# SyncE makes one of an image's 72 gathers, row by row, ahead of the first half's store and the table's writes

### Which function is being tuned?

```python
x = x + _L0_conv_ref(_gn(x), L0_conv_conv_w, L0_conv_conv_b)
x = x + _L1_conv_ref(_gn(x), w_conv, w_p, b_p, w_m, b_m, w_ad, b_ad)

# _L0_conv_ref: xn = xf / max(norm, EPS); sim = relu(xn^T xn) ** 2; out = sim @ (conv_w xf + conv_b)

# _L1_conv_ref
offset = conv2d(x, w_p, b_p, STRIDE, 1)
ad_base = 1.0 - jax.nn.sigmoid(conv2d(x, w_ad, b_ad, STRIDE, 1))
p = p_0 + p_n + offset + ad * p_n
m = jax.nn.sigmoid(conv2d(x, w_m, b_m, STRIDE, 1))
...
fx, fy = (jnp.floor(px), jnp.floor(py))
...
idx = (qx.astype(jnp.int32) * Wp + qy.astype(jnp.int32)).reshape(b, -1)
out = jax.vmap(lambda xf, i: xf[:, i])(x_flat, idx)
...
x_off = g_lt[:, None] * gather(q_lt_x, q_lt_y) + g_rb[:, None] * gather(q_rb_x, q_rb_y) \
      + g_lb[:, None] * gather(q_lt_x, q_rb_y) + g_rt[:, None] * gather(q_rb_x, q_lt_y)
x_off = x_off * mm
return conv2d(x_off, w_conv, None, ks, 0)
```

### Which lines change?

The last gather of each image (group 17, member 3) is taken from GpSimd. TensorE transposes its 128 indices into one row, VectorE turns them into offsets in that row (`idx_row`), and SyncE loads them into registers, 16 at a time, and issues one DMA of 2 KB for each of the 128 partitions, into a buffer of its own, `patch_rows`. SyncE does so in four portions of 32 rows. The first stands ahead of the store of the image before, the second behind it, the third and fourth behind the load of an image and ahead of the store of this image's first half, which the table's writes follow. The first portion waits until the indices are ready and until all sums of the image before are made, since there is one `patch_rows`. GpSimd makes 71 gathers an image in place of 72.

```diff
+ROWS_AT_ONCE, LOADED = 32, 16
...
+        patch_rows = sb("patch_rows", [P, 4 * P])
+        idx_row = sb("idx_row", [1, P], U32)
...
+        def by_rows(g, j):
+            return (g, j) == (NG - 1, GROUP - 1)
+        def patches_of(g, j):
+            return patch_rows[:] if by_rows(g, j) else patch[:, g % RING, j, :]
...
+            def gather_rows(i, par, quarter):
+                if quarter == 0:
+                    sp.wait_ge(indices_ready, i + 1)
+                    sp.sem_inc(rows_admitted, 1)
+                    sp.wait_ge(table_ends, 16 * TABLE_ENDS)
+                    sp.wait_ge(table_written, TABLE_WRITES * (i + 1))
+                    sp.sem_inc(rows_admitted, 1)
+                    need(sp, partial_sums, 3 * GROUP * NG * i)
+                    sp.sem_inc(rows_admitted, 1)
+                numbers = tables[par].rearrange("(a r) c -> a (r c)", a=1)
+                for p0 in range(ROWS_AT_ONCE * quarter, ROWS_AT_ONCE * (quarter + 1), LOADED):
+                    _, rows = nc.values_load_multi_w_load_instructions(
+                        idx_row[0:1, p0:p0 + LOADED], engines=[mybir.EngineType.SP], min_val=0,
+                        max_val=2 * P * (FRONT + HP * WP), skip_runtime_bounds_check_because="positions are clipped")
+                    for p, row in enumerate(rows):
+                        sp.dma_start(patch_rows[p0 + p:p0 + p + 1, :],
+                                     numbers[:, bass.ds(row, 4 * P)]).then_inc(rows_gathered[quarter], 16)
...
             def body(i, par, stages, load):      # SyncE
+                if "C" in stages:
+                    gather_rows(i, par, 0)
                 if "D" in stages:
                     store(i - 1, 1)
+                if "C" in stages:
+                    gather_rows(i, par, 1)
                 if "A" in stages and load:
 
                     need(sp, x1_made, 2 * (i + 1) + 2)
                     sp.dma_start(x_in[:, 1 - par, :], x[bass.ds(i + 3, 1)].rearrange("a c p -> (a c) p")).then_inc(x_loaded[1 - par], 16)
                 if "C" in stages:
+                    gather_rows(i, par, 2)
+                    gather_rows(i, par, 3)
                     store(i, 0)
                 if "B" in stages:
...
                     for j in range(GROUP):       # GpSimd
+                        if by_rows(g, j):
+                            continue
...
-                act.wait_ge(gathered[g % RING], 16 * GROUP * (NG // RING * i + g // RING + 1))
+                act.wait_ge(gathered[g % RING], 16 * gathers_until(i, g))
+                if g == NG - 1:
+                    for arrived in rows_gathered:
+                        act.wait_ge(arrived, 16 * ROWS_AT_ONCE * (i + 1))
...
+            def row_indices(m):                  # VectorE, at (g, k) == (17, 7)
+                dve.wait_ge(indices_turned, m + 1)
+                for arrived in rows_gathered:
+                    need(dve, arrived, 16 * ROWS_AT_ONCE * m)
+                nc.vector.tensor_scalar(idx_row[:], small[0:1, 0:P], float(FRONT), 2.0 * P, ALU.add,
+                                        ALU.mult).then_inc(indices_ready, 1)
...
+            def turn_indices(m, rows_before):    # TensorE, at g == 16
+                pe.wait_ge(b_vector, after(B_VECTOR, "flat", m))
+                pe.wait_ge(row_copied, rows_before)
+                nc.tensor.transpose(small[0:1, 0:P], flat[:, NT - 1, TAPS - 1:TAPS], ident[:]).then_inc(indices_turned, 1)
```

More of the change, by code:

```diff
@@ L188, in program @@
         gathered = [sem(f"gathered{r}") for r in range(RING)]
+        rows_gathered = [sem(f"rows_gathered{k}") for k in range(P // ROWS_AT_ONCE)]
+        rows_admitted = sem("rows_admitted")
+        indices_turned, indices_ready = sem("indices_turned"), sem("indices_ready")
         first_products = sem("first_products")
@@ L200, in program @@
         FILLS = 5
+        TABLE_ENDS, TABLE_WRITES = 8, 96
         predT = small[:, 16:16 + 2 * P].rearrange("p (s q k) -> p s q k", s=2, q=4)
@@ L205, in by_chunk, with gathers_until @@
             return t.rearrange("p (q s) k -> p s q k", s=2)
+        def by_rows(g, j):
+            return (g, j) == (NG - 1, GROUP - 1)
+        def patches_of(g, j):
+            return patch_rows[:] if by_rows(g, j) else patch[:, g % RING, j, :]
+        def gathers_until(i, g):
+            return (2 * GROUP - 1) * i + GROUP * (g // RING + 1) - 1 if g % RING == RING - 1 and g > RING else \
+                (2 * GROUP - (g % RING == RING - 1)) * i + GROUP * (g // RING + 1)
         def schedule(engine, start, body, tail):
@@ L281, in tail @@
                 sp.wait_ge(stats_admitted, 2 * B)
+                sp.wait_ge(rows_admitted, 3 * B)
                 sp.wait_ge(groups_admitted, NG * B)
@@ L298, in body @@
                         pool.wait_ge(b_vector, after(B_VECTOR, "idx", i))
-                        pool.wait_ge(table_ends, 16 * 8)
-                        pool.wait_ge(table_written, 96 * (i + 1))
+                        pool.wait_ge(table_ends, 16 * TABLE_ENDS)
+                        pool.wait_ge(table_written, TABLE_WRITES * (i + 1))
                     need(pool, partial_sums, 3 * GROUP * (NG * i + g - RING + 1))
@@ L324, in first_product @@
                     col = (GROUP * (g // TAPS) + j) * TAPS + g % TAPS
-                    last = nc.scalar.activation(partial[:, g % 2, j, :], patch[:, g % RING, j, 0:P], ACT.Copy,
+                    last = nc.scalar.activation(partial[:, g % 2, j, :], patches_of(g, j)[:, 0:P], ACT.Copy,
                                                 scale=weight[:, par, 0, col:col + 1])
@@ L672, in start @@
                     positions(0, 0, k)
+                row_indices(0)
                 scale_mix(1, 0)
@@ L692, in slot @@
                 if "B" in stages:
+                    if (g, k) == (17, 7):
+                        row_indices(m)
                     if (g, k) == (4, 10):
@@ L730, in body @@
                                 out=summed[:, g % SUMS, j, :] if c == 3 else partial[:, g % 2, j, :],
-                                in0=patch[:, g % RING, j, CORNER_AT[c] * P:(CORNER_AT[c] + 1) * P],
+                                in0=patches_of(g, j)[:, CORNER_AT[c] * P:(CORNER_AT[c] + 1) * P],
                                 scalar=weight[:, par, c, col:col + 1], in1=partial[:, g % 2, j, :],
@@ L828, in sums @@
                         need(pe, row_copied, 2 * n)
+                        need(pe, indices_ready, n - 1)
                         group_sum(2, mv[:, 1, 0:1], norm_tensor)
@@ L919, in start @@
                         pe.wait_ge(b_vector, after(B_VECTOR, "p0", 0))
+                        turn_indices(0, 2)
+                    if g == FIRST_UNIT + 5:
+                        pe.wait_ge(indices_ready, 1)
                     slot(-1, 1, g, "A")
@@ L947, in slot @@
                         turn_prediction()
+                    if g == 16:
+                        turn_indices(m, 2 * m + (4 if "A" in stages else 2))
                 if "A" in stages:
```

### What did one profiled run look like?

How to read it: one execution, slowest core, us unless ns; L and a number is a source line. 1 busy time by engine, 2 the same in 40 slices (tenths; PEclk the granted TensorE clock), 3 DMA queues, 4 the chain that set the end, 5 groups by cost and what they waited for, 6 DMA issues and landing times.

```text
span 2980.9 us, 52587 instructions
## 1 busy us (share of the span) xinstructions
PE 2497.1 (84%) x10246; PEld 1230.4 (41%) x10246; DVE 2244.3 (75%) x8933; ACT 1871.7 (63%) x4482; POOL 2190.6 (73%) x2311
## 2 busy tenths in 40 slices
PE   8888888888888888888888888888888888888765
PEld 4444344444344443444434444443444443444322
DVE  2687777787777777777877777877777777778776
ACT  4666666666666666666666666666666666666533
POOL 0777777777777777777777777777777777777776
PEclk9999999999999999999999999999999999999865
DMA  1777777777777777777777777777777777777776
GB/s 55 216 237 240 236 238 240 227 234 234 238 239 243 219 241 235 238 240 238 224 240 236 238 242 231 232 236 238 240 241 222 241 234 239 242 242 213 235 234 183
DMA packets 285929, 683.04 MB, mean 229 GB/s; under 512 B 42965, under 2 KB 125670, under 8 KB 285670
## 3 DMA queue, kind: packets, MB, share of 16 engines
q0 software_dynamic: 184320, 604.13, 66.8%
q1 hardware_dynamic: 101350, 76.66, 8.1%
HBM read 621.83 MB, written 58.79 MB: 228 GB/s over the span
## 4 chain that ended last, share of the span: by engine, by line
DMA 24%; POOL 22%; issue 17%; DVE 15%; ACT 10%; PE 10%; DVEq 1%; ACTq 1%; POOLq 0%; SPq 0%
DMA patch<-patches,idx 24%; POOL patch L306 22%; DVE partial L729 8%; ACT partial L325 7%; DVE summed L729 3%; PE gramian L785 2%; PE acc L795 1%; PE small L775 1%; PE turned L749 1%; PE conv L757 1%; ACT xg L346 1%; ACT relu L338 1%; ACT tT L359 1%; PE side L768 1%; PE side L769 1%
## 5 line engine op out<-in xcount | busy, mean ns | idle before, releaser
L306 POOL DMA_INDIRECT patch<-patches,idx x2304 | 2189.9, 950 | 775.3 <-issue 566.1
L729 DVE SCALAR_TENSOR_TENSOR partial<-patch,weight,partial 128x128 f32<-128x128 f32 x4608 | 1329.1, 348 | 637.2 <-ACT partial L325 634.7
L325 ACT ACTIVATE partial<-patch,weight 128x128 f32<-128x128 f32 x2304 | 716.1, 359 | 747.4 <-DMA patch<-patches,idx 582.3
L749 PE MATMUL turned<-ident,summed 128*128 128x128 f32 x2304 | 573.8, 321 | 361.2 <-DVE summed L729 334.6
L729 DVE SCALAR_TENSOR_TENSOR summed<-patch,weight,partial 128x128 f32<-128x128 f32 x2304 | 675.6, 338 | 0.1
L749 PEld LDWEIGHTS turned<-ident,summed 128*128 128x128 f32 x2304 | 310.3, 143 | 853.5 <-DVE summed L729 594.5
L757 PE MATMUL conv<-sample,wconv 128*128 128x512 f32 x1152 | 648.9, 648 | 0.0
L785 PE MATMUL gramian<-xg 128*128 128x512 f32 x1024 | 582.2, 652 | 2.0 <-ACT relu L338 1.9
L795 PE MATMUL acc<-sim,tT 128*128 128x512 f32 x1024 | 538.9, 608 | 11.5 <-DVE scaled L532 11.0
L333 ACT ACTIVATE sample<-turned 128x512 f32<-128x512 f32 x576 | 338.4, 588 | 209.1 <-PE turned L749 207.2
L338 ACT ACTIVATE relu<-gramian 128x512 f32<-128x512 f32 x512 | 303.9, 594 | 91.7 <-PE gramian L785 90.7
(11 more groups left out here) (87 smaller groups left out, 1411.0 us busy)
## 6 DMA issues: line engine op xcount, KB each, us to landing
patch<-patches,idx POOLq DMA_INDIRECT x2304, 3.8
patches<-xT SPq DMA_DIRECT2D x128, 256.0 KB
out_dram<-result SPq DMA_DIRECT2D x64, 256.0 KB, 4.0
x_in<-x_dram SPq DMA_DIRECT2D x31, 512.0 KB, 5.6
patches<-xT SPq DMA_DIRECT2D x64, 128.0 KB
wconv<-w_conv_dram SPq DMA_DIRECT2D x1, 576.0 KB, 3.9
x_in<-x_dram SPq DMA_DIRECT2D x2, 256.0 KB, 2.9
wpred<-w_pred_dram SPq DMA_DIRECT2D x1, 135.0 KB, 3.5
```

The costliest lines, as they stand in the source:

```text
L306: nc.gpsimd.indirect_dma_start(patch[:, g % RING, j, :], None, tables[par], bass.IndirectOffsetOnAxis(ap=idx[:, par, col:col + 1], axis=0) ...
L325: last = nc.scalar.activation(partial[:, g % 2, j, :], patch[:, g % RING, j, 0:P], ACT.Copy, scale=weight[:, par, 0, col:col + 1])
L729: nc.vector.scalar_tensor_tensor(out=summed[:, g % SUMS, j, :] if c == 3 else partial[:, g % 2, j, :], in0=patch[:, g % RING, j, CORNER_AT ...
L749: last = nc.tensor.transpose(turned[:, j * P:(j + 1) * P], summed[:, g % SUMS, j, :], ident[:])
```

### How long did it take before?

| | before |
|---|---|
| median time of 3 runs, us | 2982.31 |
| profiled execution, us | 2982.77 |
| span of its trace, us | 2980.9 |
| PE busy, us | 2497.1 (84%) |
| VectorE (DVE) busy, us | 2244.3 (75%) |
| GpSimd (POOL) busy, us | 2190.6 (73%) |
| ScalarE (ACT) busy, us | 1871.7 (63%) |
| gathers issued by GpSimd | 2304 |
| mean granted TensorE clock | 0.943 of full speed |

### Faster or slower?

New time over old: 0.9894, so faster.

The kernel with the change takes 2950.41 us (median of 4 runs, 2945.23 to 2952.32) against 2982.12 us for the kernel before: the ratio is 0.9894, 95% interval 0.9882 to 0.9906. It is faster by 31.7 us, or 1.1%. The prediction had 3037 us, slower.

The account below looks back on a forecast made before the run. The prediction took GpSimd's gathers to bound the kernel, but SyncE's 128 rows at 0.62 us to make the next table some 6 us late: 92 us an image in place of 90.3, 55 us slower, 3037 us, range 2938 to 3200.

Parts of the forecast that it names:

- the gathers bound the kernel, at 1.25 us each: GpSimd: 2304 gathers, one every 1.255 us, set the pace; one of 72 fewer gives back up to 40 us.
- SyncE's rows could make the table late: SyncE's queue: 128 rows ahead of the next table's writes bring GpSimd the table near 85 us, some 6 us late.
- the term of 0.62 us a row: SyncE's row DMAs: estimated issue cost with register address and load, 79 us for an image's 128 rows.
- the bound below which the prediction itself had the table in time: SyncE's rows: register load and address under 0.15 us a row leave the table in time, the gather saved in full.
- the store, the six writes and their landing: SyncE's work after the rows, until GpSimd has the next table: about 6 us on top of 79 us.
- The sum for a late table: Two images take 85 + 99 = 184 us, 92 each in place of 90.3, so 55 us slower over 32 images.
- The break-even of 0.59 us a row: SyncE's row cost at which nothing is gained; each 0.01 us above it costs 20 us.
- the other side: The case for a faster kernel: table in time, gather saved in full, 2942 us; chance of faster 0.42.

### Why was the prediction wrong?

**The main cause.** The kernel took 2950.4 us in place of 2982.1. GpSimd issues a gather every 1.25 us and sets the pace of the whole kernel; the change takes 32 of 2304 gathers from it, and SyncE issues its row DMAs and the next table's writes early enough that GpSimd hardly ever waits for the table. With the rows fetched by SyncE and the gather made by GpSimd as well, the kernel took 2983.6 us, ratio 1.0001 to the kernel before: all of the gain hangs on the gather that GpSimd no longer makes. With neither the gather nor the rows it took 2941.8 us, against 2983.3 for the kernel before in the same series, which is the full 40 us.

**That the gathers bound the kernel, at 1.25 us each: right.** The saving of up to 40 us was read from the gathers' count and their first and last start; the kernel that makes neither the gather nor the rows saved 41.6 us.

**That SyncE's rows could make the table late: the mechanism was right, its size was wrong.** The prediction let SyncE issue 128 rows ahead of the next table's writes, had the table come 6 us late for GpSimd, and so every image longer. This step failed, in the term of 0.62 us a row. The rows of the trace bounded only an issue with a fixed address (0.31 to 0.44 us); what the address from a register and its load add was guessed at some 0.2 us. Measured, a load of 16 registers costs 1.36 us, 0.085 a row, the arithmetic and the move on the address 33 and 29 ns, and everything together 0.49 us a row: 62.4 us for the 128 where the sum had 79. The load and address come to 0.15 us a row, the bound below which the prediction itself had the table in time. A second term was off the other way: the store, the six writes and their landing were put at 6 us, and are 1943.78 - 1936.77 = 7.0 us of issue and 5.7 us to land, together 12.7. In the image read from the trace the rows' first load begins near 1873 us, so the table was there some 76.5 us into the image, where the prediction had 85 and GpSimd needed it at 80. The kernel stood on the good side by about 4 us, and the forecast changed its sign on that.

**The sum for a late table: right in its form.** The prediction let two images take the time until the table is there and 99 us more. With 32 of the rows fetched a second time, 160 an image, this sum gives 94.8 us an image; the trace has 95.5, the kernel took 3133.8 us in its one run, and GpSimd waited 6.99 us ahead of the first gather of the image that was read. So the steepness beyond the deadline was right. The break-even of 0.59 us a row was not: with 12.7 us in place of 6 for the store, the writes and their landing the same sum puts it near 0.54 (an estimate). The measured 2950.41 us lay close to the time that the prediction named for the other side, 2942 us.

**The 8 us that the time of 2942 us leaves out.** They are there only with the rows: 2950.4 us with them, 2941.8 without. Two losses show in the traces. First, a gather that starts up to 0.5 us after VectorE's addition of the input has started ends 0.82 us after that addition does, and so lasts up to 1.5 us in place of 0.95. Such gathers lose 10.3 us in all in the trace after, 7.4 without the rows and 5.4 in the kernel before. With the rows fetched and the gather made as well it is 5.1 us, so fetching rows does not by itself raise it; that the phase of VectorE against GpSimd is another is the likely reason, and was not tested. Second, the table comes so close to its deadline that a few images wait: in the profiled run two, 1.5 us in all. The two together are 4.4 of the 8 us between the traces with and without rows; the rest is spread thin over the gathers and was not traced.

With the addition reading one operand from PSUM, which takes away the first loss alone, the kernel took 2948.8 us, no clear gain: ten images then waited for the table, 13 us in all. There the table was 1.7 us later within an image, and GpSimd's next image began 0.4 us sooner. With the last 32 rows moved behind the table's writes as well it was 2939.6 us. So where the table has under 4 us to spare, time that GpSimd gains elsewhere can be lost again in waiting for it. What the move of these 32 rows brings by itself wasn't tried, so how the 8 us divide between the two stays open, and so do the last 3.9 us between 2939.6 and the 2935.7 us of the same kernel without rows.

The Trainium skill's page "SBUF — State Buffer", section "Who interferes with whom", has a VectorE instruction with two SBUF inputs contend with a GpSimd instruction that reads SBUF, the one that starts first holding the shared port until it is done. In one direction the trace agrees: gathers behind the addition were held up (to as much as 1.47 us, in place of 0.95), and with one operand moved to PSUM none was. In the other it does not: 40 of the 64 additions started while a gather ran, and all 64 lie between 675 and 716 ns.

The addition is only the longest of its kind. Of the 101 gathers of 1.00 us and more in the trace after, 93 end 0.80 to 0.84 us after a VectorE instruction that ran when they started, 37 of them after the addition and the others after short instructions of the index arithmetic, such as the one that makes `pos` from `pos`. These remain with the addition in PSUM, and account for 46 of the 50 such gathers there, none of them over 1.16 us.

### What carries over to other kernels?

When one engine issues work at a fixed pace and bounds the kernel, moving one piece in 72 to an idle queue is worth up to that piece's pace, if the queue's other duties keep their deadlines (here 31.7 of 40 us); so write down each duty's deadline and how far ahead of it the queue finishes, with the landing time. A queue of small DMAs is priced by the whole loop, register loads included, and where no row shows that price the forecast's sign should not hang on it: here 0.1 us a row decided between 1% faster and 2% slower. Of a queue's work, place first what another engine waits for soonest: with the addition in PSUM in both, the same 128 rows took 9 us less with a quarter of them behind the table's writes than with all ahead of them.

### What did the runs show of the hardware?

- 128 DMAs of 2 KB, each with an address from a register, are issued by SyncE at 0.49 us each with all loads. The load of 16 registers from SBUF takes 1.24 us (median), and 1.36 us pass from the issue ahead of it to the next DMA.
- A gather of GpSimd that starts within 0.5 us behind a VectorE addition with two SBUF operands lasts until 0.82 us after that addition's end, so up to 1.5 us in place of 0.95; those that start 0.02 us or more ahead of it stay at 0.95 us in the kernels before and after. With one operand in PSUM the effect of the addition is gone. Behind shorter VectorE instructions the same 0.82 us shows, and gathers last up to 1.16 us.
- Freed time moved on: taking all gathers of over 1.16 us away left the kernel at 2948.8 us against 2950.4, as waits for the table took their place. The landing of a table write varies in that trace from 2.3 to 8.7 us.
